# Attention block on one core: order of the key products, an fp32r turn of the maxima, a shorter judgement of the top 128, and 512-column chunks in the first MLP layer

## What was changed

In `attend`, a chunk pair of turned scores issues the two key products of both chunks first and the marks after them (the wait for the marks moves behind the key products). The maxima are turned with an fp32r unit matrix instead of in fp32. The judgement loses two reductions and a few small operations; three tests move to GpSimd's `place_ranks`. The merge of the segment maxima runs for tiles 0 and 1 before the last half of the scores is copied, and the search in tile 2 after it. ScalarE makes the third pass of round 0 of unit k+1 before the second pass of round 2 of unit k. TensorE makes the first scores of unit k+2 before the last-but-one turned pair. In `widen` a chunk has 512 columns: 9 chunks and 6 PSUM banks in place of 12 and 8.

```diff
 def place_ranks(u, turn):                                     # GpSimd
     ...
     nc.gpsimd.tensor_tensor(off[:, u % 2], ranks[:], rank[:].unsqueeze(2).to_broadcast([P, UNIT, DEPTH]), ALU.subtract)
+    nc.gpsimd.tensor_scalar(allowed[:, u % 2], rank[:], -0.5, None, ALU.is_gt)
+    nc.gpsimd.tensor_scalar(deep[:], rank[:], DEPTH - 0.5, None, ALU.is_lt)
+    pool.wait_ge(neg_made.sem, upto(neg_made, u, 1, 0, turn))
+    wait_apart(pool)
+    nc.gpsimd.tensor_scalar(within[:], row_max[:, u % RING], 0.25, None, ALU.is_lt)
+    pool.drain()
+    nc.gpsimd.tensor_tensor(allowed[:, u % 2], allowed[:, u % 2], deep[:], ALU.mult)
+    pool.drain()
+    nc.gpsimd.tensor_tensor(allowed[:, u % 2], allowed[:, u % 2], within[:], ALU.mult)
 def turned_scores(u, p, turn):                                # TensorE
     ...
-        pe.wait_ge(masked.sem, upto(masked, u, NEAR_TILES, NEAR_TILES - 1, turn))
-        pe.wait_ge(last_masked.sem, upto(last_masked, u, 1, 0, turn))
     pe.wait_ge(exped.sem, upto(exped, u, CHUNK_PAIRS, p - 2, turn))
-    for c in range(2):
-        key product; 2 fp8 marks products; bf16 steep marks product; keys_one product
+    for c in range(2):
+        key product; keys_one product
+    if p == 0:
+        pe.wait_ge(masked.sem, ...); pe.wait_ge(last_masked.sem, ...)
+    for c in range(2):
+        2 fp8 marks products; bf16 steep marks product
 def turn_maxima(u, turn):
-    last = nc.tensor.matmul(ps_s[0:2, j, UQ:512], neg_max[:, u % RING, j].bitcast(F32), unit[:], start=True, stop=True)
+    last = nc.tensor.matmul(ps_s[0:2, j, UQ:512], neg_max[:, u % RING, j], round_unit[:], start=True, stop=True)
 def window(k, turn):                                          # TensorE
-    both(5)
+    weighted(k - 2, 5, turn)
     score_if(k + 2, 0)
+    turned_scores(k - 2, 7, turn)
     tally(k - 1, turn)
 def window(k, turn):                                          # ScalarE
-    tiles = [..., (k, 2, 0), (k, 2, 1), (k + 1, 0, 2), (k, 2, 2)]
+    tiles = [..., (k, 2, 0), (k + 1, 0, 2), (k, 2, 1), (k, 2, 2)]
 def judge(u, turn):                                           # VectorE
     nc.vector.scalar_tensor_tensor(hit_value[:], off[:, u % 2], NEAR, best[:], ALU.is_lt, ALU.mult)
-    nc.vector.tensor_scalar(hit[:], off[:, u % 2], NEAR, None, ALU.is_lt)
     ...
-    nc.vector.tensor_reduce(found, hit[:], axis=AX.X, op=ALU.add)
-    nc.vector.scalar_tensor_tensor(sure[:], row_max[:, a], 0.25, sure[:], ALU.is_lt, ALU.mult)
-    (found *= sure; found *= kth > -0.25; found *= hidden; good = sum of found, each after a drain)
+    nc.vector.tensor_tensor(sure[:], sure[:], allowed[:, u % 2], ALU.mult)
+    (hidden = hidden <= kth; sure *= kth > -0.25; found = sure * hidden)
 def window(k, turn):                                          # VectorE
-    largest(2)
+    merge((0, 1))
     keep_half(k + 1, 5, turn)
     negate_maxima(k + 1, turn)
-    merge()
+    largest(2)
+    merge((2,))
     judge(k - 1, turn)
 def widen(nc, t, mid_hi, mid_lo):
-    12 chunks of CH = 384 columns, banks n % 8
+    WIDE_CHUNKS = 9 chunks of WIDE = 512 columns, banks n % WIDE_BANKS = 6
```

More of the change, by code:

```diff
@@ L489, in attend @@
         unit = sb("unit", [P, P])
+        round_unit = sb("round_unit", [P, P], F32R)
         out_rows = sb("out_rows", [D + 1, UQ])
@@ L507, in attend @@
         ranks = sb("ranks", [P, UNIT, DEPTH])
-        hit, hit_value = sb("hit", [P, UNIT, DEPTH]), sb("hit_value", [P, UNIT, DEPTH])
+        hit_value = sb("hit_value", [P, UNIT, DEPTH])
         kth = sb("kth", [P, 2, UNIT])
@@ L511, in attend @@
         sure, hidden = sb("sure", [P, UNIT]), sb("hidden", [P, UNIT])
+        allowed, deep = sb("allowed", [P, 2, UNIT]), sb("deep", [P, UNIT])
+        within = sb("within", [P, UNIT])
         best_again, rank_again, sure_again = sb("best_again", [P, DEPTH]), sb("rank_again", [P, 1]), sb("sure_again", [P, 1])
@@ L714, in _ @@
             pe.wait_ge(pool_set, 3)
-            pe.wait_ge(constants, 7)
+            pe.wait_ge(constants, 8)
             def score(u, half, turn):
@@ L737, in turned_scores @@
                     pe.wait_ge(cols_loaded[u % 2].sem, upto_slot(cols_loaded, u, turn))
+                pe.wait_ge(exped.sem, upto(exped, u, CHUNK_PAIRS, p - 2, turn))
+                chunks = [slice((2 * p + c) * P, (2 * p + c + 1) * P) for c in range(2)]
+                for c in range(2):
+                    nc.tensor.matmul(bank[:, c, 0:UQ], keys[:, head, chunks[c]], q_cols[:, u % 2, 0], start=True, stop=False)
+                    if p == 0 and c == 0:
+                        pe.wait_ge(shift_made.sem, upto(shift_made, u, 1, 0, turn))
+                    nc.tensor.matmul(bank[:, c, 0:UQ], keys_one[:, head, chunks[c]], q_cols[0:D + 2, u % 2, 1], start=False, stop=False)
+                if p == 0:
                     pe.wait_ge(masked.sem, upto(masked, u, NEAR_TILES, NEAR_TILES - 1, turn))
                     pe.wait_ge(last_masked.sem, upto(last_masked, u, 1, 0, turn))
-                pe.wait_ge(exped.sem, upto(exped, u, CHUNK_PAIRS, p - 2, turn))
+                    wait_apart(pe)
                 for c in range(2):
-                    out, chunk = bank[:, c], slice((2 * p + c) * P, (2 * p + c + 1) * P)
-                    nc.tensor.matmul(out[:, 0:UQ], keys[:, head, chunk], q_cols[:, u % 2, 0], start=True, stop=False)
                     for j in range(NEAR_TILES):
[L745 to L749, removed]
+                        nc.tensor.matmul(bank[:, c, j * P:(j + 1) * P], marks[:, u % RING * UNIT + j, chunks[c]], unit8[:], start=False, stop=False)
+                    last = nc.tensor.matmul(bank[:, c, NEAR_TILES * P:UQ], steep_marks[:, u % 2, chunks[c]], minus_unit[:], start=False, stop=True)
                 last.then_inc(turned.sem, 1)
@@ L773, in tally @@
                 pe.wait_ge(shift_made.sem, upto(shift_made, u, 1, 0, turn))
-                nc.tensor.matmul(ps_s[0:1, 0, UQ:UQ + UNIT + 1], one_each[:], verdict[:], start=True, stop=True).then_inc(tallied.sem, 1)
+                nc.tensor.matmul(ps_s[0:1, 0, UQ:UQ + UNIT], one_each[:], found, start=True, stop=True).then_inc(tallied.sem, 1)
             def window(k, turn):
@@ L800, in window @@
                 turn_maxima(k - 1, turn)
-                both(5)
+                if there(k - 2, turn):
+                    weighted(k - 2, 5, turn)
                 score_if(k + 2, 0)
+                if there(k - 2, turn):
+                    turned_scores(k - 2, 7, turn)
                 if there(k - 1, turn):
@@ L851, in window @@
             def window(k, turn):
-                tiles = [(k, 1, 0), (k, 1, 1), (k, 1, 2), (k + 1, 0, 0), (k + 1, 0, 1), (k, 2, 0), (k, 2, 1), (k + 1, 0, 2), (k, 2, 2)]
+                tiles = [(k, 1, 0), (k, 1, 1), (k, 1, 2), (k + 1, 0, 0), (k + 1, 0, 1), (k, 2, 0), (k + 1, 0, 2), (k, 2, 1), (k, 2, 2)]
                 for i, (u, r, j) in enumerate(tiles):
@@ L882, in _ @@
             nc.vector.tensor_copy(unit8[:], unit[:], saturate=False).then_inc(constants, 1)
+            nc.vector.tensor_copy(round_unit[:], unit[:]).then_inc(constants, 1)
             nc.vector.tensor_scalar(minus_unit[:], unit[:], -1.0, None, ALU.mult).then_inc(constants, 1)
@@ L923, in largest, with merge @@
                 took["top"] = own.n
-            def merge():
+            def merge(tiles):
                 flat = segment_top[:].rearrange("p j s e -> p j (s e)")
@@ L930, in merge @@
                 wait_apart(dve)
-                for j in range(UNIT):
+                for j in tiles:
                     nc.vector.max(best[:, j, 0:8], flat[:, j]).then_inc(own.sem, own.one())
-                first = own.n - UNIT
-                for j in range(UNIT):
-                    dve.wait_ge(own.sem, own.upto(first + j + 1))
+                first = own.n - len(tiles)
+                for n, j in enumerate(tiles):
+                    dve.wait_ge(own.sem, own.upto(first + n + 1))
                     wait_apart(dve)
                     nc.vector.match_replace(rest[:, j], best[:, j, 0:8], flat[:, j], BELOW_ALL).then_inc(own.sem, own.one())
-                first = own.n - UNIT
-                for j in range(UNIT):
-                    dve.wait_ge(own.sem, own.upto(first + j + 1))
+                first = own.n - len(tiles)
+                for n, j in enumerate(tiles):
+                    dve.wait_ge(own.sem, own.upto(first + n + 1))
                     wait_apart(dve)
@@ L957, in judge @@
                 nc.vector.tensor_reduce(kth[:, u % 2], hit_value[:], axis=AX.X, op=ALU.add)
-                nc.vector.tensor_reduce(found, hit[:], axis=AX.X, op=ALU.add)
-                nc.vector.scalar_tensor_tensor(sure[:], row_max[:, a], 0.25, sure[:], ALU.is_lt, ALU.mult)
+                nc.vector.tensor_tensor(sure[:], sure[:], allowed[:, u % 2], ALU.mult)
                 dve.drain()
-                nc.vector.tensor_tensor(found, found, sure[:], ALU.mult)
                 nc.vector.tensor_tensor(hidden[:], hidden[:], kth[:, u % 2], ALU.is_le)
```

(44 more changed lines are left out.)

## What the kernel has to compute

```python
q, k, v = heads(conv1x1(x, Wq, bq)), heads(conv1x1(x, Wk, bk)), heads(conv1x1(x, Wv, bv))   # 2 x 8 heads, N = 48*48 = 2304, 64 wide
scores = einsum('bhnd,bhmd->bhnm', q, k) * 64 ** -0.5
kth    = top_k(scores, 128)[0][..., -1:]            # the 128th largest of each row
attn   = softmax(where(scores >= kth, scores, min))
o  = conv1x1(einsum('bhnm,bhmd->bhnd', attn, v), Wo, bo) + x
h1 = relu(batchnorm(conv1x1(o, W1, b1), g1, be1))   # 512 -> 2048 channels, 4608 tokens
h2 = batchnorm(conv1x1(h1, W2, b2), g2, be2)        # 2048 -> 512
return h2 + o
```

## Where the time went without the edit

| | before |
|---|---|
| median of 3 runs | 4768.76 us |
| profiled execution, its time | 4762.54 us |
| profiled execution, its span | 4760.9 us |
| PE busy | 4264.0 us (90%) |
| DVE busy | 3652.1 us (77%) |
| ACT busy | 3194.8 us (67%) |
| POOL busy | 1189.0 us (25%) |
| mean granted TensorE clock | 0.957 of full speed |

### Profiler output for the unedited kernel

One profiled execution on the slowest core, in us unless ns is written; L12 is line 12 of the kernel. 1 busy time (PEld: TensorE's weight loads), 2 busy tenths in 40 slices (PEclk: granted clock), 3 DMA queues, 4 the chain that ended last, 5 costly groups with the idle time before them and its releaser, 6 DMA issues. The chain is left out here.

```text
span 4760.9 us, 80184 instructions
## 1 busy us (share of the span) xinstructions
PE 4264.0 (90%) x23700; PEld 3149.1 (66%) x23700; DVE 3652.1 (77%) x7232; ACT 3194.8 (67%) x3430; POOL 1189.0 (25%) x2970
## 2 busy tenths in 40 slices
PE   8996799999979999999787999997999679998996
PEld 7884566666646666665454666664665579998996
DVE  5555799999989989999898999998997343335455
ACT  2221899999979989998677999897997224551002
POOL 0000333333323333333222333332332210000000
PEclk9997799999989999999889999998999889998998
DMA  5442102201111111111101012020110652225334
GB/s 175 155 146 63 42 26 47 47 26 45 39 31 44 28 45 27 45 46 28 40 22 41 26 45 48 26 48 21 45 28 12 176 161 110 110 98 177 94 94 174
DMA packets 253457, 321.51 MB, mean 68 GB/s; under 512 B 105937, under 2 KB 237361, under 8 KB 247793
## 3 DMA queue, kind: packets, MB, share of 16 engines
q1 hardware_dynamic: 241168, 286.83, 21.5%
q0 software_dynamic: 4832, 19.40, 1.2%
q10 hardware_dynamic: 6912, 9.44, 0.6%
HBM read 202.04 MB, written 113.54 MB: 66 GB/s over the span
## 5 line engine op out<-in xcount | busy, mean ns | idle before, releaser
L825 ACT ACTIVATE marks<-scores,now 128x2304 fp8e5<-128x2304 f32 x864 | 1910.3, 2211 | 270.4 <-POOL now L685 220.7
L759 PE MATMUL ps_o<-probs,vals 128*65 128x384 f32 x3456 | 1271.2, 490 | 78.0 <-ACT probs L832 78.0
L743 PE MATMUL ps_t<-q_cols,keys 128*128 128x384 f32 x1728 | 795.3, 460 | 201.7 <-DVE marks L1077 148.0
L893 DVE TENSOR_SCALAR_CACHE_REDUCE scores<-ps_s 128x1152 f32<-128x1152 f32 x576 | 777.7, 1350 | 100.1 <-PE ps_s L728 94.9
L728 PE MATMUL ps_s<-keys,q_rows 128*128 128x384 f32 x3456 | 758.1, 356 | 49.6 <-DVE scores L893 28.3
L921 DVE MAX8 segment_top<-low 128x8 f32<-128x576 f32 x1152 | 787.7, 745 | 0.4
L759 PEld LDWEIGHTS ps_o<-probs,vals 128*65 128x65 f32 x3456 | 450.4, 137 | 477.8 <-issue 344.1
L914 DVE SCALAR_TENSOR_TENSOR low<-marks,scores 128x2304 f32<-128x2304 fp8e5 x288 | 736.2, 2556 | 28.9 <-ACT marks L825 24.2
L749 PE MATMUL ps_t<-q_cols,keys_one 66*128 66x384 f32 x1728 | 731.9, 424 | 0.0
L832 ACT ACTIVATE probs<-ps_t 128x768 f32<-128x768 f32 x864 | 689.7, 798 | 39.1 <-PE ps_t L749 36.6
L728 PEld LDWEIGHTS ps_s<-keys,q_rows 128*128 128x128 f32 x3456 | 639.4, 196 | 89.9 <-issue 42.0
(11 more groups left out here) (240 smaller groups left out, 6894.6 us busy)
## 6 DMA issues: line engine op xcount, KB each, us to landing
scratch_h<-h SPq DMA_DIRECT2D x16, 2304.0 KB, 7.6
h_raw<-scratch_h SPq DMA_DIRECT2D x192, 192.0 KB, 2.4
q_rows<-scratch_q_hi SPq DMA_DIRECT2D x192, 96.0 KB, 2.4
q_rows<-scratch_q_lo SPq DMA_DIRECT2D x192, 96.0 KB, 2.5
q_cols<-scratch_q_hi SPq DMA_DIRECT2D x192, 96.0 KB, 2.4
x_raw<-in_x POOLq DMA_DIRECT2D x12, 768.0 KB, 5.4
scratch_q_hi<-part_hi SPq DMA_DIRECT2D x48, 192.0 KB, 1.9
scratch_q_lo<-part_lo SPq DMA_DIRECT2D x48, 192.0 KB, 1.9
```

Of the source, the lines that this page charges most:

```text
L743: nc.tensor.matmul(out[:, 0:UQ], keys[:, head, chunk], q_cols[:, u % 2, 0], start=True, stop=False)
L759: last = nc.tensor.matmul(ps_o[0:D + 1, 0:UQ], vals[:, head, 2 * p + c], probs[:, (u * CHUNK_PAIRS + p) % 2, c], start=p == 0 and c == 0, ...
L825: nc.scalar.activation(marks[:, u % RING * UNIT + j], kept_scores(u, j), ACT.Sign, bias=now[:, u % RING, j, 0:1], scale=-1.0, accum_out=co ...
L893: nc.vector.tensor_scalar(kept_scores(u, j)[:, h * (N // 2):(h + 1) * (N // 2)].rearrange("p (c x) -> p c x", c=3), ps_s[:, :, 0:UQ], 1.0, ...
```

## On the chip

Change in run time: -1.8%.

The changed kernel takes 4680.72 us (median of 4 runs, 4679.59 to 4684.67), against 4769.09 us for the kernel before in the same comparison. The ratio is 0.9822, with a 95% interval of 0.981 to 0.9834: 88 us less.

What follows compares the result with a forecast made beforehand. It took TensorE, VectorE and ScalarE as nearly full at once in the attention, and TensorE as bounding the widening. Windows 1.1 us shorter counted 95 us, the widening 7: 4769 - 95 - 7 = 4667 us, range 4615 to 4735.

Steps and rivals of the forecast that it cites:

- ScalarE's wait for GpSimd: Attention, after round 0: most of ScalarE's 2.20 us wait per window for the moved threshold goes, some comes back.
- TensorE's work: Attention window: TensorE saves its 0.77 us wait for exponentials, perhaps 0.4 us for the maxima, little by regrouped products.
- the maxima: TensorE in the attention window: perhaps 0.4 us of the 0.82 us for the maxima is saved.
- the regrouped products: TensorE in the attention window: little is saved, since the regrouped products stream the same columns.
- VectorE's work: Attention window: VectorE loses about five small operations, some 0.8 us.
- The widening: Widening, bounded by TensorE: 2304 matmuls of 384 columns take 399 us, 1728 of 512 take 392 us: 7 us less.
- The rival: Attention: ScalarE's forward pass waits for VectorE, GpSimd delays the next start, 0.4 us per window; 4800 us; slower: chance 0.07.

## Afterwards

### Why the prediction was right, and which terms were mis-sized

**The outcome and its main cause.** The kernel got 88 us faster, 4769.1 to 4680.7 us (ratio 0.9822, 0.981 to 0.9834), and the forecast of 4667 us (4615 to 4735) had the side and about the size. In the profiles 74 of 83 us are gone before the widening and 7.7 us in it. The main cause is that VectorE, whose own chain of about 30.4 us fills nearly the whole attention window, now waits less for TensorE's results: 65.9 us over the attention loop instead of 132.6 us, 67 us less, where the loop got 72 us shorter. In the stretch read closely that is 0.48 us per window instead of 1.15 us. No single edit does it. With ScalarE's order put back, the kernel took 4728.8 us; with TensorE's products put back, 4729.3 us; with the judging put back, 4735.2 us. Each costs 48 to 54 us, together 151 us or about twice the attention's gain, so the edits need one another. Alone, the products gave 30 us, and ScalarE's order with the split merge cost 31 us. That three engines stood within 3 points of each other in busy share (95.75, 94.03 and 93.21 of 100 us) fits this, but no run varies it. Not all of these prices are of ordinary windows. With the judging put back about 23 of the 54 us, and with ScalarE's order and the split merge alone all of the 31 us, lie in windows that grew uneven, mostly where TensorE's granted clock fell to 0.50 for a few microseconds: 20 and 30 of 90 windows, against 11 before and 7 after the change.

**ScalarE's wait for GpSimd.** The forecast said that most of the 2.20 us wait would go and that some would come back at VectorE's last half of the scores. The wait is gone from the stretch read (there is one of 2.5 us in the whole loop). What came back was 9.5 us of waits for scores and 4.2 us of waits for the scaled threshold in 300 us, 1.4 us a window, where before there had been 1.3 us in the whole 300 us. So this was right in kind, and two thirds came back: undoing the order made the median window 0.55 us longer. The forecast took the last half to come 1.4 us sooner. By the lengths in the timeline it is 1.7 us, the 2.74 us search that moved behind it less the 1.06 us merge that moved ahead.

**TensorE's work.** The forecast counted 0.4 us for the maxima and next to nothing for the regrouped products. By starts, the maxima gave 0.54 us and the regrouping 0.07 us per pair, 0.6 us a window, so the forecast put a term at next to nothing that was as large as the other. This 1.2 us was worth 0.43 us of the median window when it was put back, and 0.25 us when it came alone (0.37 us in windows in which the clock held): the rest was idled away.

**VectorE's work: the term with the wrong size.** The forecast credited VectorE with 0.8 us less, for about five operations. The judging lost four and the reading of the verdict gained one, and the judging got 0.64 us shorter. But the merge in two parts costs 0.58 us more, so VectorE's chain kept its length. The forecast took the split to be free and looked only at when it delivers the last half. It also started from a window of 31.3 us, estimated from a count of matmuls, that measures 31.61 us. The window fell by 0.76 us to 30.85 us, where 1.1 us to 30.2 us was forecast, and the loop gave 72 us where 95 us was forecast. The split was nevertheless the most valuable edit: with the merge in one piece the kernel took 4774.3 us, all of the gain lost, because VectorE then waits about 2.2 us per window (20.1 us in nine) for the tally behind ScalarE's and TensorE's 8.4 us.

**The widening.** The forecast priced it from the spacing of starts, 0.173 us for 384 columns and 0.227 us for 512, and got 7 us. It measured 7.7 us (400.9 to 393.2 us). The Trainium skill, "TensorE: Matmul & The Clock Gate", section "Back-to-back issue gap", gives about 131 ns as the sustained spacing of load and multiply pairs at 512 columns. In this case's trace the pairs of fp32r matmuls are 227 ns apart, close to that page's isolated figure of 216 ns, and the trace decides; by 131 ns the stage would take an estimated 226 us (1728 matmuls), far below the 393 us measured.

**The rival.** The forecast's way to a slower kernel was that the pass drawn forward waits for VectorE as long as it had waited for GpSimd, and that GpSimd's six more operations delay the next start. The first half is real in kind: with ScalarE's order and the split merge alone, ScalarE waited 15.0 us in 300 us for scores, 1.6 us a window against the earlier 2.20 us, and the kernel took 4796.6 us. Its undisturbed windows were none the longer for it, though (31.50 us against 31.61 us): the loss is in the windows with a fall of the clock, a cost that the forecast did not have. In the full change ScalarE's waits for scores are 9.5 us in 300 us, and the kernel gains. The second half did not show: GpSimd has five more operations, not six, and in the 300 us read ScalarE no longer waits for it.

### What to carry to other kernels

When several engines are over 93% busy in one loop, follow the engine whose own chain is nearly the period, and count what it waits for; a wait on another engine is worth only what of it arrives there. Before pricing a reordering, lay the two paths between a hand-over and its answer side by side: here they were 8.3 and 8.4 us, and moving 2.7 us of work from one side of a hand-over to the other decided 94 us. Beside the median window, look at how many windows leave it, and at the granted clock in them: by the median window alone (31.65 us against 31.61 us) the kernel that lost 31 us had lost next to nothing. The Trainium skill, "Perfetto Trace Analysis", section "Identifying the Most-Contended Engine", advises to optimise the most contended engine first, and not to judge TensorE by its matmul busy time but by the FLOPs it does and by its weight loads. The trace agrees: TensorE had the fullest row (95.75 of 100 us, with weight loads at 61.68), and cutting its work alone gave only 30 of the 88 us. Of the engines that the page judges by busy time, VectorE was the fullest (94.03), and it was its waits that paid.

### What the runs showed of the hardware

Regrouping matmuls of unlike types, without changing a column of them, made a pair of chunks 0.07 us shorter (3.53 to 3.46 us): four fp32r products in a row and then the fp8 and bf16 ones, in place of two alternations. Whether the order or the number of changes between types matters was not tested.

GpSimd's operations on 3 to 12 elements per partition take up to 2.5 us instead of 0.2 us when they start under VectorE's pass with two SBUF inputs, and end just after it. In the attention of the kernel before, 233 of the 239 GpSimd instructions that started under such a pass took over 1 us and ended no sooner than the pass. In its timeline:

```profile
2007.46 2.55 DVE L914 SCALAR_TENSOR_TENSOR low<-marks,scores 128x2304 f32<-128x2304 fp8e5 x1
2007.54 2.52 POOL L605 TENSOR_TENSOR part<-ends,width 128x3 f32<-128x3 f32 x1
...
2019.43 2.50 POOL L594 TENSOR_TENSOR to_point<-now,ends 128x12 f32<-128x12 f32 x1
```

The second one falls under the pass of 2019.30 to 2021.86 shown further up, and lies on the path that made ScalarE wait 2.20 us. This agrees with the Trainium skill, "GPSIMD Engine Reference", section "Specifications", which calls GpSimd's SBUF interfaces shared with VectorE, with contention for VectorE instructions that have two SBUF inputs. VectorE's pass itself is not slowed: all of them took 2.54 to 2.59 us.

TensorE's clock can fall more often though the matmuls are the same. In the kernel with ScalarE's order and the split merge alone, 30 of 90 windows had a stretch at 0.50 of full clock, and 24 of the 25 short ones (under 8 us) began right behind an idle time of TensorE of 1.3 us or more. But over 60 such idle times were not followed by one. One such window took 33.32 us, the one before it 31.50 us.
